# Attention products in plain 32-bit floats at a lag of one step, and a step table per batch

### Which function is being tuned?

```python
# x: (4, 256, 256)
h = layernorm(x); Q, K, V = heads(h' @ W + b)            # h' = h * ln_g + ln_b after a second norm
A = softmax(mask(Q @ K.T / sqrt(16)))                    # 256 x 256 for each head and batch
x = x + (A @ V) @ Wo + bo
x = x + einsum('emk,enk->emn', quant_fp8(layernorm(x)), quant_fp8(ctx))
z = layernorm(x)
p = softmax(z @ router_w.T); rw, sel = top_k(p, 8); rw = rw / sum(rw)
x = x + sum_e( (silu(z @ w_gate[e]) * (z @ w_up[e])) @ w_down[e] * weight_e )   # 32 experts
```

### What does the change do?

The exponential's 32-bit result and 32-bit V go straight into `attend`: six 32-bit products with 17 columns each take the place of twelve 16-bit ones with 51. The copies, subtractions and sums of parts are gone, for probabilities and for V. The probabilities have four buffers instead of two and three. `attend` follows one step after the transposed scores instead of three. The division goes from GpSimd to VectorE, once per batch instead of twice. Each stage of a batch's chain has its own step and its own bank for each batch; the turns begin at step 50 instead of 54.

```diff
-AV_LAG = 3
+AV_LAG = 1
+NPT = 4
-AT = {"transpose": 2, "low": 3, "project": 4, "residual": 5, "LN2": 6, "scales": 7, "round": 9, "turn": 12,
-      "context0": 13, "context1": 14, "LN3": 16, "transpose3": 17, "low3": 18}
-AT_LAST = {"transpose": 2, "low": 3, "project": 7, "residual": 8, "LN2": 9, "scales": 10, "round": 12, "turn": 15,
-           "context0": 16, "context1": 17, "LN3": 19, "transpose3": 20, "low3": 21}
-LOGITS = (23, 19, 20, 22)
-SPLIT_HI_AT = {43: 0, 45: 1}
-SPLIT_LO_AT = {44: ((0, 0), (0, 1)), 45: ((0, 2),), 47: ((1, 0),), 48: ((1, 1),), 49: ((1, 2),)}
-ROUTE_AT = (51, 70)
-FIRST_HIDDEN = 48
-FIRST_TURN = 54
+AT = {"transpose": (20, 28, 41, 48), "project": (22, 30, 43, 50), "LN2": (24, 32, 45, 52),
+      "scales": (25, 33, 46, 53), "round": (27, 35, 48, 54), "turn": (30, 37, 50, 56), "context0": (31, 38, 52, 57),
+      "context1": (33, 39, 53, 59), "LN3": (36, 41, 55, 61), "transpose3": (37, 42, 56, 62),
+      "logits": (40, 44, 58, 64)}
+BANK = {"transpose": (6, 6, 7, 6), "project": (7, 7, 7, 6), "turn": (6, 6, 7, 6), "context0": (6, 6, 6, 6),
+        "context1": (7, 7, 7, 6), "transpose3": (7, 6, 7, 7), "logits": (6, 6, 7, 6)}
+SPLIT_HI_AT = {43: 0, 44: 1}
+SPLIT_LO_AT = {43: ((0, 0), (0, 1), (0, 2)), 45: ((1, 0),), 46: ((1, 1),), 47: ((1, 2),)}
+ROUTE_AT = (47, 67)
+FIRST_HIDDEN = 45
+FIRST_TURN = 50
...
     # ScalarE, pair m
-                    if m >= 2:
-                        act.wait_ge(g["pl16"], m - 1)
-                    act.activation(pt[:, m % 2], TB[:, :, P:512], ACT.Exp, scale=DH ** -0.5).then_inc(g["e_ready"], 1)
-                    act.wait_ge(g["e_ready"], m + 1)
-                    act.activation(pth[m % 3][:, :], pt[:, m % 2], ACT.Copy).then_inc(g["ph16"], 1)
+                    if m >= NPT:
+                        act.wait_ge(g["av_ready"], m - NPT + 1)
+                    act.activation(pt[:, m % NPT], TB[:, :, P:512], ACT.Exp, scale=DH ** -0.5).then_inc(g["e_ready"], 1)
...
     # GpSimd, pair m
-                    pool.tensor_tensor(ptl[m % 3][:, :], pt[:, m % 2], pth[m % 3][:, :], ALU.subtract
-                                       ).then_inc(g["pl16"], 1)
...
     # TensorE, attend(m)
-                pe.wait_ge(g["ph16"], m + 1)
-                pe.wait_ge(g["pl16"], m + 1)
+                pe.wait_ge(g["e_ready"], m + 1)
                 for a in range(2):
                     h = 2 * hp + a
                     for qt, kt, blk in ((0, 0, 1), (1, 0, 2), (1, 1, 0)):
-                        for j, prob in enumerate((pth, ptl)):
-                            o = h % (2 * HB)
-                            mm = pe.matmul(OB[:, qt, o * VP:(o + 1) * VP],
-                                           prob[m % 3][:, a, blk * P:(blk + 1) * P],
-                                           vs[:, 2 * b + kt, h].rearrange("p i w -> p (i w)"),
-                                           start=(o == 0 and kt == 0 and j == 0),
-                                           stop=True, skip_group_check=True)
+                        mm = pe.matmul(OB[:, qt, h * VW:(h + 1) * VW], pt[:, m % NPT, a, blk * P:(blk + 1) * P],
+                                       vs[:, 2 * b + kt, h, :], start=(h == 0 and kt == 0), stop=True,
+                                       skip_group_check=True)
...
     # VectorE, values of a block of rows, and after a batch's last pair
-                dve.tensor_tensor(vf[:, t % 2], ps[:, M0 + t % 2, 0:D], bvb[:, :], ALU.add).then_inc(g["vev"], 1)
+                dve.tensor_tensor(vs[:, t, :, 0:DH], heads(ps[:, M0 + t % 2, 0:D]), heads(bvb[:, :]), ALU.add).then_inc(g["vev"], 1)
...
+            def divide_rows(b):
+                dve.wait_ge(g["av_ready"], NPAIR * (b + 1))
+                o4 = OB[:, :, 0:NH * VW].rearrange("p q (h w) -> p q h w", w=VW)
+                dve.reciprocal(rinv[:, b], o4[:, :, :, DH]).then_inc(g["rin"], 1)
+                dve.wait_ge(g["rin"], b + 1)
+                for q in range(2):
+                    dve.tensor_tensor(avn[:, 2 * b + q, :].rearrange("p (h d) -> p h d", h=NH),
+                                      o4[:, q, :, 0:DH],
+                                      rinv[:, b, q].unsqueeze(2).to_broadcast([P, NH, DH]), ALU.mult
+                                      ).then_inc(g["avt_n"], 1)
```

More of the change, by code:

```diff
@@ L38 @@
 VW = DH + 1
-VP = 3 * VW
-HB = NPAIR // 2
 EPS = 1e-5
@@ L127, in decoder_layer @@
     mask_t = sb("mask_t", [P, 2, P], BF16)
-    zeros_bf = sb("zeros_bf", [P, HALF], BF16)
     xs = sb("xs", [P, NT, D], F32)
@@ L181, in decoder_layer @@
     kst = sb("kst", [P, NPAIR, T], F32R)
[L182 to L190, removed]
+    vs = sb("vs", [P, NT, NH, VW], F32)
+    pt = sb("pt", [P, NPT, 2, 384], F32)
     cw = sb("cw", [P, 2 * NB, D], F32, over=address["pt"])
@@ L228, in decoder_layer @@
         names = ("ah al ambs amxs atp av_ready avt_n bias_x cab car cen cev cs1 cs2 cs3 cs4 csb csc csf ctr ctp down e_ready "
-                 "exs fin ftp gate ghi glo hhi hlo hmul lg lmxs mng mnl mtp osums pff ph16 phh pj pl16 pll qam qev "
+                 "exs fin ftp gate ghi glo hhi hlo hmul lg lmxs mng mnl mtp  pff phh pj pll qam qev "
                  "qs1 qs2 qs3 qs4 qsb qsc qsf qtp reps rev rev2 rin rp rtp rwt s_max s_ready silu t_ready tmul "
-                 "tps up vsub v3 vev vpj whi wlo wo wrs wrts wss wte wtp wus x1 x2 xmm xscs yev yev1 yh yl ytp yzero "
+                 "tps up vev vpj whi wlo wo wrs wrts wss wte wtp wus x1 x2 xmm xscs yev yev1 yh yl ytp yzero "
                  "zff zh zl ztp").split()
@@ L249, in unit_of, with bank_of @@
             return None
[L251 to L255, removed]
         def rows_of(step, name):
[L259 to L264, removed]
+            return AT[name].index(step) if step in AT[name] else None
+        def bank_of(name, b):
+            return ps[:, BANK[name][b], :]
         def load_group(sp, n, buf):
@@ L296, in heads @@
             return v.rearrange("p (h d) -> p h d", h=NH)
[L298 to L312, removed]
         def row_blocks(b):
@@ L325, in rsqrt @@
                 pool.tensor_tensor(nmr[:, ln, t], nmr[:, ln, t], rstd[:, ln, t], ALU.mult).then_inc(ln_rs[ln], 1)
[L327 to L334, removed]
         def add_output_bias(pool, t):
@@ L514, in route @@
                 dve.wait_ge(g["lg"], b + 1)
-                dve.tensor_reduce(lmx[:, t2], ps[:, logits_bank(b), 0:2 * NE].rearrange("p (t e) -> p t e", t=2),
+                dve.tensor_reduce(lmx[:, t2], bank_of("logits", b)[:, 0:2 * NE].rearrange("p (t e) -> p t e", t=2),
                                   AX.X, ALU.max, negate=True).then_inc(g["lmxs"], 1)
@@ L606, in _ @@
         def _(pool):
-            pool.memset(zeros_bf[:, :], 0.0).then_inc(g["yzero"], 1)
-            pool.memset(vs[:, :, :, 0, DH:VW], 1.0).then_inc(g["yzero"], 1)
-            pool.memset(vs[:, :, :, 1:3, DH:VW], 0.0).then_inc(g["yzero"], 1)
+            pool.memset(vs[:, :, :, DH:VW], 1.0).then_inc(g["yzero"], 1)
             pool.wait_ge(d_const, 16)
@@ L618, in _ @@
                                    ).then_inc(g["zl"], 1)
-            pool.wait_ge(g["yzero"], 3)
             for i in (2, 3):
@@ L622, in _ @@
                 pool.tensor_tensor(wl[:, i], wraw[:, i], wh[:, i].bitcast(F32), ALU.subtract).then_inc(g["wlo"], 1)
-            for t in range(4):
-                for i in range(2):
-                    value_rest(pool, t, i)
             for step in range(STEPS):
[L628 to L631, removed]
                 if step < NB:
@@ L651, in _ @@
                     add_output_bias(pool, step - BIAS_X)
-                m = step - LAG
-                if 0 <= m < NB * NPAIR:
-                    pool.wait_ge(g["ph16"], m + 1)
-                    pool.tensor_tensor(ptl[m % 3][:, :], pt[:, m % 2], pth[m % 3][:, :], ALU.subtract
-                                       ).then_inc(g["pl16"], 1)
-                m = step - LAG - AV_LAG
-                if 0 <= m < NB * NPAIR and m % HB == HB - 1:
-                    divide_heads(pool, m // HB)
                 q = step - FIRST_TURN
@@ L663, in _ @@
                     turn_tmul(pool, q)
-                for ln, name in ((1, "residual"), (2, "context1")):
-                    b = rows_of(step - (ln == 2), name)
+                for ln, name in ((1, "project"), (2, "context1")):
+                    b = rows_of(step - 1, name)
                     if b is not None:
@@ L722, in stacked @@
             def stacked(u):
[L724 to L727, removed]
+                for i in range(2):
+                    stack_evac(act, u, 0, i)
             def routing_out(h):
                 act.wait_ge(g["wtp"], h + 1)
-                act.activation(wT_sb[:, h * HALF:(h + 1) * HALF], ps[0:NE, M1, :], ACT.Copy
+                act.activation(wT_sb[:, h * HALF:(h + 1) * HALF], ps[0:NE, M0, :], ACT.Copy
                                ).then_inc(g["wte"], 1)
@@ L747, in _ @@
                     projected(u)
[L748 to L751, removed]
```

(97 more changed lines are left out.)

### What did one profiled run look like?

How to read it: one execution, slowest core, us unless ns; L and a number is a source line. 1 busy time by engine, 2 the same in 40 slices (tenths; PEclk the granted TensorE clock), 3 DMA queues, 4 the chain that set the end, 5 groups by cost and what they waited for, 6 DMA issues and landing times.

```text
span 406.6 us, 5800 instructions
## 1 busy us (share of the span) xinstructions
PE 338.4 (83%) x2037; PEld 265.0 (65%) x2037; DVE 234.2 (58%) x458; ACT 204.4 (50%) x328; POOL 282.3 (69%) x225
## 2 busy tenths in 40 slices
PE   0369658799988847467799898998999999999995
PEld 0247446456665635455588677886888888888883
DVE  4786687766577576655555474544543544444433
ACT  2226422389876978521665444735454454445331
POOL 3363276968878979493488786749896877986830
PEclk9999998999996969559699999999999999999999
DMA  7400000026000000000852674364664665466101
GB/s 230 155 1 0 2 0 1 6 65 172 2 6 2 6 0 2 0 2 22 235 168 67 174 195 133 95 162 115 191 172 130 177 193 166 122 164 202 61 0 52
DMA packets 53053, 37.05 MB, mean 91 GB/s; under 512 B 36025, under 2 KB 46689, under 8 KB 53025
## 3 DMA queue, kind: packets, MB, share of 16 engines
q1 hardware_dynamic: 52528, 35.93, 31.8%
q10 hardware_dynamic: 496, 0.76, 0.6%
HBM read 35.36 MB, written 1.18 MB: 90 GB/s over the span
## 4 chain that ended last, share of the span: by engine, by line
PE 65%; DVE 13%; ACT 8%; POOL 6%; issue 3%; DMA 2%; SPq 1%; POOLq 0%; DVEq 0%; ACTq 0%
PE ps L444 50%; POOL ptl L656 2%; PE ps L938 2%; DMA wraw<-in_L_attn_Wo 2%; PE ps L886 2%; ACT pt L766 2%; DVE pl L1200 2%; PE ps L942 2%; PE ps L1100 2%; DVE hl L543 2%; PE ps L959 2%; DVE mx L1331 2%; PE ps L887 2%; PE ps L962 1%; DVE stats L1133 1%
## 5 line engine op out<-in xcount | busy, mean ns | idle before, releaser
L343 POOL TENSOR_TENSOR gl<-wstage,gh 128x768 fp32r<-128x768 f32 x48 | 88.7, 1851 | 20.5 <-ACT gh L428 20.5
L356 POOL TENSOR_TENSOR tg<-sg,wb 128x512 f32<-128x512 f32 x48 | 70.1, 1461 | 26.9 <-ACT sg L414 25.1
L543 DVE TENSOR_TENSOR hl<-hf,hh 128x512 fp32r<-128x512 f32 x48 | 53.3, 1111 | 42.4 <-ACT hh L418 42.4
L444 PE MATMUL ps<-zth,gh 128*128 128x512 f32 x192 | 77.1, 402 | 0.7 <-ACT sg L414 0.7
L444 PE MATMUL ps<-ztl,gh 128*128 128x512 f32 x192 | 75.9, 395 | 0.0
L444 PE MATMUL ps<-zth,gl 128*128 128x512 f32 x192 | 75.9, 395 | 0.0
L539 DVE TENSOR_TENSOR hf<-ps,tg 128x512 f32<-128x512 f32 x48 | 33.1, 691 | 56.9 <-POOL tg L356 56.8
L418 ACT ACTIVATE hh<-hf 128x512 fp32r<-128x512 f32 x48 | 30.2, 630 | 70.3 <-DVE hf L539 70.3
L656 POOL TENSOR_TENSOR ptl<-pt,pth 128x768 f16<-128x768 f32 x32 | 52.8, 1653 | 11.1 <-ACT pth L772 10.8
L428 ACT ACTIVATE gh<-wstage 128x768 fp32r<-128x768 f32 x48 | 39.9, 839 | 21.3 <-PE ps L444 11.8
L444 PEld LDWEIGHTS ps<-zth,gh 128*128 128x128 f32 x192 | 37.0, 193 | 8.9 <-ACT sg L414 1.1
(11 more groups left out here) (154 smaller groups left out, 636.3 us busy)
## 6 DMA issues: line engine op xcount, KB each, us to landing
wstage<-in_L_ffn_w_gate SPq DMA_DIRECT2D x32, 192.0 KB, 3.8
wstage<-in_L_ffn_w_up SPq DMA_DIRECT2D x32, 192.0 KB, 4.3
wstage<-in_L_ffn_w_down SPq DMA_DIRECT2D x16, 384.0 KB, 5.0
wb<-routing_t SPq DMA_DIRECT2D x32, 192.0 KB, 3.0
wb<-routing_t SPq DMA_DIRECT2D x32, 128.0 KB, 2.9
wb<-routing_t SPq DMA_DIRECT2D x32, 64.0 KB, 2.7
xs<-in_x SPq DMA_DIRECT2D x4, 256.0 KB, 7.8
cw<-in_ctx SPq DMA_DIRECT2D x1, 1024.0 KB, 9.9
```

What stands on the lines that cost most here:

```text
L343: pool.tensor_tensor(gl[:, r % 2, part], wstage[:, r % 2, part], gh[:, r % 2, part].bitcast(F32), ALU.subtract).then_inc(g["glo"], 1)
L356: pool.tensor_tensor(tg[:, q % 2], sg[:, q % 2], wb[:, r % 2, c], ALU.mult).then_inc(g["tmul"], 1)
L444: mm = pe.matmul(dst, a, b, start=first and k == 0 and j == 0, stop=last and k == n - 1 and j == 2, skip_group_check=True)
L543: dve.tensor_tensor(hl[:, q % 3], hf[:, q % 2], hh[:, q % 3].bitcast(F32), ALU.subtract).then_inc(g["hlo"], 1)
```

### How fast was the old version?

| what | value |
|---|---|
| time, median of 3 runs | 410.65 us (408.85 to 411.18) |
| profiled execution, its own time | 408.42 us |
| profiled execution, span in the trace | 406.6 us |
| mean granted TensorE clock | 0.944 |
| PE busy | 338.4 us (83%) |
| POOL busy | 282.3 us (69%) |
| DVE busy | 234.2 us (58%) |
| ACT busy | 204.4 us (50%) |
| share of the ending chain: PE, DVE, ACT, POOL | 65%, 13%, 8%, 6% |

### Faster or slower?

Slower: a run takes 16.8% more time than it did.

The changed kernel takes 478.04 us (median of 4 runs, 477.56 to 480.83) against 409.99 us before (also 4 runs). The ratio is 1.1675, with a 95% interval of 1.1639 to 1.1712: 17% slower, 68 us. The profiled execution took 478.49 us, with a span of 476.7 us.

What follows compares the result with a forecast made beforehand. TensorE was taken to set the end, by when its last almost gapless 210 us of expert products start. 410.65 + 31 us of added products - 25 us coming back gave 417 us, between 401 and 429.

Steps and rivals of the forecast that it cites:

- at most 41 us can come back: TensorE from 70 to 195 us: 29.6 us idle plus 11.8 us lost to the lower clock cap the gain.
- 11.8 us went to the lower clock: TensorE's work from 70 to 195 us: 0.15 x 25.9 plus 0.27 x 29.3, counted as time that could come back.
- at least 2.9: Attention step at lag one: transposed scores 0.77, exponential 0.82, products 1.28 us make at least 2.9 us.
- Six 32-bit products were to take 1.28 us: Each attention step: twelve records bound by weight loading replace 0.30 us of 16-bit products; 31 us more over 32 steps.
- The strongest way out that the prediction named: Attention products bound by columns: 0.65 us a step, 11 us added against 25 given back, 397 us in all.
- The 25 us that were to come back: Idle and low-clock TensorE time, 70 to 195 us: half to two thirds of at most 41 us returns.

### Why was the prediction wrong?

The prediction was 417 us, between 401 and 429; measured are 478.0 us. It had the direction and missed the size by 61 us.

**The main cause.** With six 32-bit products of 17 columns in every step the granted clock of TensorE fell to its lower level, 1.2 GHz, for most of the attention: 0.57 on average from 84 to 238 us, though TensorE was busy 147.9 of those 154 us.

```profile
84.00:238.00 154.00, 147.91 (x780) 122.59 (x780) 44.12 (x123) 39.84 (x63) 11.38 (x15) 0.57 0.07 17
```

With 102 columns in place of 17 in the same products, as many loads and more work, the clock stayed at 1.00 and the kernel took 429.8 us. These 48.2 us of the 68 are the clock's (a little more, since the wider products are dearer by 0.07 us a step). Another 28.8 us lie between that kernel and the one with cheap 16-bit products at the same lag of one (401.0): the dearer products and the wait for the exponential behind them. Everything else gained 9.0 us (401.0 against 410.05). 48.2 + 28.8 - 9.0 is 68.0. The 28.8 us are no pure price, since the kernel with 16-bit products had a lower clock in a part of its attention (0.83 from 84 to 159 us).

The clock's loss needed the narrow products and was made larger by the lag of one step. With the products left at 17 columns and the lag of three put back, the kernel took 443.8 us, 34 less; from there 102 columns took it to 418.15, 25.6 less. With 102 columns the lag is worth 11.7 us (429.8 against 418.15).

**The step that failed** is "at most 41 us can come back", and there "11.8 us went to the lower clock". It took the clock as something that a busier TensorE could only win back, and priced each added product at 2.4 GHz. In the rows of the kernel before, the stretches in which TensorE was less busy were those with the lower clock (25.91 of 35 us at 0.85, 29.34 of 45 at 0.73). They had no stretch of many narrow 32-bit products, and the prediction had no term for one. The opposite came: PE's idle time went, and the clock with it. A group of products that took 1.25 us at the high level took 2.38 at the lower one, and all other products of the step slowed with it, so that a step came to 5.35 us (4.92 without the context's transposes) where at least 2.9 were forecast. The Trainium skill, "TensorE: Matmul & The Clock Gate", "HAM oscillation — how this bites in real kernels", puts the fall of the clock down to gaps in which TensorE waits. No such gap is needed here: with the products alone changed and a lag of three, PE was busy 98.94 of 99 us at a clock of 0.60. The measurement decides. Nor are the short waits of the lag of one enough: with 102 columns they were there, 3.25 us from one product group to the next with the exponential between, and the clock stayed at 1.00.

**The price of the products was right.** Six 32-bit products were to take 1.28 us at full clock, because loading 128 by 128 weights bounds them and not their columns; they took 1.25, and 1.32 with 102 columns. That the columns don't set it is shown; that the load does is not told apart from another fixed price of a 32-bit product. The strongest way out that the prediction named, a price by columns of 0.65 us a step and 397 us in all, is thereby refuted. The Trainium skill, "TensorE: Matmul & The Clock Gate", "Weight-path perf modes — Fast Weight Load (FWL) and DoubleRow", says that the quick way of loading weights is used for 128 weights of a type that isn't FP32. The trace agrees: six products took 0.16 us in bf16 and 1.25 us in 32 bits.

**The 25 us that were to come back held at full clock for a lag of three, not for the lag of one that the change has.** With 102 columns the products of a step took 1.32 us, 1.02 more than the 0.30 before, which is 32.6 us in 32 steps. With a lag of three and the new table that kernel took 418.15 us against 410.26: about 25 us came back. With the lag of one it took 429.8 against 410.05: only 13 came back. The prediction saw the wait for the exponential, in a step of at least 2.9 us, but let its gaps fall under the 25 us. At full clock the step was 3.25 us with a lag of one and 2.85 with a lag of three. So this term was too large by 12 us, a second and smaller error beside the clock. The step at a lag of one also went with an earlier fall of the clock: with 17 columns it fell at 85 us, with a lag of three at 130 us in the run of 443.8 us.

**What the relief of the other engines brought.** GpSimd lost 72 us of work and ScalarE 35. From the end of the attention to the first turn it is 22.4 us instead of 31.6, as hoped; the turns themselves take 206.7 us instead of 198.6. That is the new table's doing: with the table of before and 32-bit products they took 198.8 us. The likely reason, not tested, is that more of batch 2's chain lies in the turns. Net it is about 1 us.

**What stays open.** Why the fall comes so much earlier with the lag of one, and what sets the moment at which it comes with a lag of three (110 us in one kernel, 130 in another, both without a gap just before it), the runs don't tell. Nor do they tell whether it was the columns themselves that held the clock with 102 columns and with the added products, or the smaller share of time that loading weights then took. In the changed kernel the clock fell again at 92, 132, 146 and 184 us, each time within about half a us of a wait for the exponential (of 0.1 to 0.9 us), but the first fall, at 85 us, had none so near. In the kernels with a lag of three and 17 columns two runs differed by 9 and 14 us, the slower one with the lower mean clock; with 102 columns four runs lay within 2 us.

### What carries over to other kernels?

Don't price a 32-bit product with few columns by its columns: here 17, 32 and 102 cost nearly the same. Then ask what the stream around it does to TensorE's clock: a long stretch of products that load 128 by 128 weights in 32 bits for a few columns can run at half clock while TensorE is never idle, and then all other products in it cost 1.6 to 2 times as much too. Read the clock row beside the PE row; where a high busy share stands beside a low clock, widening one operand is a cheap test of whether the clock comes back. A lag of one step between TensorE and the engine that feeds it can put that engine's time on the chain: the exponential of 0.82 us cost 11.7 us over 32 steps at full clock, and with the narrow 32-bit products, where it also went with an earlier fall of the clock, 34 us.

### What did the runs show of the hardware that was not expected?

- TensorE ran at its lower level in a stream without idle time: busy 72.00 of 72 us at a clock of 0.56 with 17 columns and a lag of three. The same stream with 102 columns ran at 1.00, in 86.68 busy us of 88.
- More work was less time twice: 48.2 us saved by six times the columns in the products with V, and 26 us saved by 128 added products that nothing reads.
- The clock came back inside the slow stretch of the changed kernel while or right after TensorE computed wider products. In its timeline the twelve products of Wo with 256 columns, the first of which starts at 135.66 us, run 0.21 us apart, and the products with V after them took 1.25 us again instead of 2.39. The same was seen at 177 us, again with Wo; at 129 us four products of 128 columns (L990) were all that the step had more than others. No run takes these products out, so this is what went together and not a shown cause:

```profile
132.35 2.39 PE ps L911 x12
134.73 0.73 PE ps L889 x4
135.46 0.54 PE ps L892 x2
136.00 2.56 PE ps L404 x12
138.56 0.73 PE ps L868 x4
...
139.78 1.25 PE ps L911 x12
```

- A 32-bit product of 128 by 128 weights is two records. With 17 columns they take 0.104 us each at full clock and 0.198 at the lower one; the router's, with 32 columns, take 0.106 and 0.203.
